# A graph kernel's adjacency build: groups of sixteen destinations, five record columns with a range each

**Trace summary.** The page is one execution under the profiler, slowest core; times in us unless marked ns, Lnnn a source line. Parts: engine busy times, 40 slices in busy tenths (PEclk is TensorE's granted clock), DMA queues, the critical chain, the costliest instruction groups (busy, mean ns, idle before and its releaser), DMA issues. The chain is left out here.

```text
span 4425.3 us, 76827 instructions
## 1 busy us (share of the span) xinstructions
PE 3798.7 (86%) x27371; PEld 2041.9 (46%) x27371; DVE 2825.7 (64%) x6898; ACT 1210.2 (27%) x2648; POOL 2071.1 (47%) x1925
## 2 busy tenths in 40 slices
PE   3777777769999997999999999746999999989995
PEld 1344444435445554444444444433456555555553
DVE  7999999731222212677766666432598877777875
ACT  1555555300110000233333333202522222222221
POOL 0000000266000000678777777702577777777775
PEclk7999999879989997899999999866699998889897
DMA  4212212377425346222222222157832222222222
GB/s 150 55 55 55 55 55 55 119 302 269 163 93 204 139 167 279 69 42 44 43 40 39 39 41 39 22 136 296 287 62 53 46 45 45 45 41 44 49 44 30
DMA packets 344682, 426.54 MB, mean 96 GB/s; under 512 B 247187, under 2 KB 281501, under 8 KB 333033
## 3 DMA queue, kind: packets, MB, share of 16 engines
q1 hardware_dynamic: 233184, 376.11, 25.2%
q0 software_dynamic: 56960, 28.03, 5.8%
q10 hardware_dynamic: 54154, 17.42, 1.8%
HBM read 328.75 MB, written 92.58 MB: 95 GB/s over the span
## 5 line engine op out<-in xcount | busy, mean ns | idle before, releaser
L1401 POOL DMA_INDIRECT rows<-typed_table,ring x720 | 859.1, 1193 | 250.6 <-issue 218.2
L1118 PE MATMUL L_ps<-ring,L_T 128*128 128x448 fp8e4 (+1 forms) x4802 | 691.0, 396 | 72.5 <-DMA ring<-adj 49.7
L482 PE MATMUL cells<-keys,lows 128*128 128x392 f16 x2352 | 536.2, 349 | 193.2 <-DVE keys L464 192.9
L1749 PE MATMUL l_ps_g<-ring,h_part 128*128 128x512 f16 (+1 forms) x2436 | 620.1, 389 | 0.0
L464 DVE TENSOR_SCALAR keys<-iotaC,recs 128x392 f16<-128x392 f16 x2352 | 571.6, 318 | 1.3
L1719 POOL DMA_INDIRECT ring<-typed_table,l_idxA x432 | 480.8, 1113 | 169.5 <-issue 130.4
L1118 PEld LDWEIGHTS L_ps<-ring,L_T 128*128 128x128 f16 (+1 forms) x4802 | 339.0, 107 | 412.5 <-issue 73.2
L1719 POOL DMA_INDIRECT l_rows<-typed_table,l_idxA x400 | 445.0, 1113 | 121.9 <-issue 121.0
L532 ACT ACTIVATE ring<-cells 128x392 fp8e4<-128x392 f32 x784 | 390.0, 498 | 376.6 <-PE cells L482 375.0
L482 PEld LDWEIGHTS cells<-keys,lows 128*128 128x128 f16 x2352 | 279.5, 149 | 445.5 <-DVE keys L464 417.8
L1125 DVE SCALAR_TENSOR_TENSOR L_Y<-L_ps,L_scale,dinvB 128x448 f32<-128x448 f32 x98 | 66.9, 683 | 610.7 <-PE L_ps L1118 610.7
(11 more groups left out here) (254 smaller groups left out, 4461.9 us busy)
## 6 DMA issues: line engine op xcount, KB each, us to landing
ring<-adj SPq DMA_DIRECT2D x71, 2744.0 KB, 10.8
adj<-ring SPq DMA_DIRECT2D x14, 2744.0 KB, 8.9
typed_table<-ring SPq DMA_DIRECT2D x49, 765.0 KB, 5.1
krow<-src_div_row SPq DMA_DIRECT2D x112, 256.0 KB
l_krow<-src_div_row SPq DMA_DIRECT2D x87, 256.0 KB
l_trow<-type_row SPq DMA_DIRECT2D x98, 180.0 KB
attr<-in_he POOLq DMA_DIRECT2D x25, 512.0 KB, 6.3
recs<-edge_records SPq DMA_DIRECT2D x784, 3.0 KB, 1.6
```

The costliest lines, as they stand in the source:

```text
L482: ins = pe.matmul(cells[g % CB][:, 0:COLS], lows[g // QG % 3][:, :, g % QG * KT + j], keys[g % OB][:, j, :], start=j == 0, stop=j == KT - 1)
L1118: ins = pe.matmul(bank[at:at + rows, 0:CH], d["T"][:, k, 0:rows], ring[r][:, k, :], start=n < side, stop=n >= NT - side, tile_position=(0, ...
L1401: r_tok_[g] = r_in[b].by(pool.indirect_dma_start(rows[b][:, j, :], None, t1_dram, bass.IndirectOffsetOnAxis(ap=idxA[:, k * SUP + j:k * SUP ...
L1749: ins = pe.matmul(ps_g[p][:, 0:HE], parts[p][0:m, j, :], hot[b][0:m, j, h * HE:(h + 1) * HE], start=j == 0, stop=j == GJ - 1)
```

**Starting point.**

- time, median of 3 runs: 4426.39 us (4421.64 to 4427.71)
- profiled execution, its own time: 4429.21 us
- span of its profile: 4425.3 us
- VectorE busy in the span: 2825.7 us (64%)
- TensorE busy in the span: 3798.7 us (86%)
- first to last key compare: 85.0 to 839.3 us
- VectorE busy from 330 to 440 us: 108.22 of 110 us

**Computes.**

```python
def gcn_conv(x, src, dst, W, b, n):
    h = x @ W
    deg = jnp.zeros((n,), x.dtype).at[dst].add(1.0) + 1.0
    dinv = jax.lax.rsqrt(deg)
    norm = dinv[src] * dinv[dst]
    agg = jax.ops.segment_sum(h[src] * norm[:, None], dst, num_segments=n)
    agg = agg + h * (dinv * dinv)[:, None]
    return agg + b
...
src, dst = (edge_index[0], edge_index[1])
h = leaky(gcn_conv(x, src, dst, enc_W0, enc_b0, n))
h = leaky(gcn_conv(h, src, dst, enc_W1, enc_b1, n))
...
```

**Change tried.** A group now holds 16 dsts, and its records come as five columns of 128 consecutive records each, so that a column of the record tile covers a short run of the sorted dsts. Each column is compared only with its own range of the group's dsts (`WINDOWS`, in dsts: 6, 9, 10, 8 and 4 wide), 49 cells to a dst. The key changes its order from (group, high part, dst) to (dst, high part). The counts of a group lie in two PSUM banks of 8 dsts each, so a column whose range crosses the middle is multiplied in two parts; there are 3 pairs of banks. One eviction copies both banks and puts the two orders right. The degree columns move into a bank with the degree sums, which adds one wait.

```diff
--- before.py
+++ after.py
@@ -29,16 +29,19 @@
 EPS = 1e-5
 SLOPE = 0.01
 WIN = 64
-GD = 8
+GD = 16
 NG = NP // GD
 GC = CH // GD
-KT = 3
+WINDOWS = ((0, 6), (2, 11), (5, 15), (8, 16), (12, 16))
+KT = len(WINDOWS)
 SLOTS = KT * P
 SUB = 32
 NSUB = -(-EP // (SUB * P))
 COLS = NT * GD
-BG = 8
-QG = 4
+CW = NT * max(b - a for a, b in WINDOWS)
+HD = GD // 2
+BG = 4
+QG = 2
 QT = QG * KT
 NB = NG // BG
 BC = GC // BG
@@ -184,7 +187,7 @@
     bad = sb(life, "bad", [P, 4])
     allones = sb(life, "allones", [P, P])
     goff = sb(life, "goff", [1, NG], I32)
-    iotaC = sb(life, "iotaC", [P, COLS], F16)
+    iotaC = sb(life, "iotaC", [P, CW], F16)
     ones16 = sb(life, "ones16", [P, 32], F16)
     diag = sb(life, "diag", [P, P // 2], FP8)
     spread = sb(life, "spread", [P, P])
@@ -226,7 +229,6 @@
     slin = sb(setup, "slin", [P, ET], I32)
     dlin = sb(setup, "dlin", [P, ET], I32)
     shi = sb(setup, "shi", [P, ET], I32)
-    d8 = sb(setup, "d8", [P, ET], I32)
     dstI = sb(setup, "dstI", [P, ET], I32)
     nextI = sb(setup, "nextI", [P, ET], I32)
     gap = sb(setup, "gap", [P, ET])
@@ -248,7 +250,7 @@
     below = [sb(setup, f"below{j}", [P, NG], F16) for j in range(4)]
     goffF = sb(setup, "goffF", [1, NG])
     zf = sb(setup, "zf", [P, 2 * MROWS * F // P])
-    colsI = sb(setup, "colsI", [P, COLS], I32)
+    colsI = sb(setup, "colsI", [P, CW], I32)
     relT = sb(setup, "relT", [R90, 256])
     relO = sb(setup, "relO", [R90, 256])
     flag = setup.enter_context(nc.psum_tensor("flag", [P, 512], F32))
@@ -273,7 +275,7 @@
     loaded = load(act, W[:, :], t["wpack"])
 
     step(pool, pool.iota(startI[:, :], pattern=[[GD, NG]], base=0, channel_multiplier=0))
-    p_start = step(pool, pool.iota(colsI[:, :], pattern=[[1, COLS]], base=0, channel_multiplier=0))
+    p_start = step(pool, pool.iota(colsI[:, :], pattern=[[1, CW]], base=0, channel_multiplier=0))
     step(pool, pool.iota(iotaPi[:, :], pattern=[[0, 1]], base=0, channel_multiplier=1))
     step(pool, pool.iota(iota128[:, :], pattern=[[1, P]], base=0, channel_multiplier=0, allow_small_or_imprecise_dtypes=True))
     link(pool, pool.memset(I128[:, :], 0.0))
@@ -299,9 +301,7 @@
     step(dve, dve.tensor_scalar(key1I[:, :], slin[:, :], KK - 1, None, ALU.bitwise_and))
     link(dve, dve.tensor_scalar(slin[:, :], slin[:, :], P - 1, None, ALU.bitwise_and))
     step(dve, dve.tensor_copy(rec[:, :, 0], slin[:, :]))
-    link(dve, dve.tensor_scalar(d8[:, :], dlin[:, :], (1 << 13) - GD, None, ALU.bitwise_and))
-    link(dve, dve.scalar_tensor_tensor(gap[:, :], d8[:, :], float(COLS // GD - 1), dlin[:, :], ALU.mult, ALU.add))
-    r_tok = link(dve, dve.scalar_tensor_tensor(rec[:, :, 1], shi[:, :], float(GD), gap[:, :], ALU.mult, ALU.add))
+    r_tok = link(dve, dve.scalar_tensor_tensor(rec[:, :, 1], dlin[:, :], float(NT), shi[:, :], ALU.mult, ALU.add))
     need(sp, r_tok)
     s_recs = Counted(nc, "records_stored")
     s_recs.by(sp.dma_start(rec_dram[0:EP, :].rearrange("(p k) c -> p (k c)", p=P), rec[:, :, :].rearrange("p k c -> p (k c)")), 16)
@@ -394,17 +394,17 @@
     ring = [sb(life, f"ring{r}", [P, NT, CH], FP8) for r in range(RING)]
     dinvB = sb(life, "dinvB", [P, NP])
     build = ExitStack()
-    RB, OB, CB = 4, 4, 5
+    RB, OB, CB = 4, 4, 3
     recs_in = [sb(build, f"recs{i}", [P, BG, KT, 2]) for i in range(RB)]
     lo16 = [sb(build, f"lo16_{i}", [P, BG * KT], F16) for i in range(2)]
     iotaQ = sb(build, "iotaQ", [P, P, QT], F16)
     lows = [sb(build, f"lows{i}", [P, P, QT], F16) for i in range(3)]
-    keys = [sb(build, f"keys{i}", [P, KT, COLS], F16) for i in range(OB)]
+    keys = [sb(build, f"keys{i}", [P, KT, CW], F16) for i in range(OB)]
     part_deg = sb(build, "part_deg", [P, 2 * CH])
     deg_sum = sb(build, "deg_sum", [P, 1])
-    cells = banks(build, "cells", CB)
+    cells = [build.enter_context(nc.psum_tensor(f"cells{i}", [P, 2, 512], F32)) for i in range(CB)]
     degs = build.enter_context(nc.psum_tensor("degs", [P, 512], F32))
-    degN = build.enter_context(nc.psum_tensor("degN", [P, 512], F32))
+    degN = degs[:, CH:CH + NT]
     spreadN = build.enter_context(nc.psum_tensor("spreadN", [P, 512], F32))
     s_in_rec = [nc.alloc_semaphore(f"rec_in{i}") for i in range(RB)]
     s_hot = nc.alloc_semaphore("onehots_made")
@@ -421,7 +421,7 @@
     s_wide = nc.alloc_semaphore("dinv_spread")
     s_widec = nc.alloc_semaphore("dinv_spread_kept")
 
-    DEG_MM, DEG_COPY, DEG_SUM, DEG_ROOT, DEG_INV, DEG_WIDE = 30, 34, 38, 40, 42, (44, 48)
+    DEG_MM, DEG_COPY, DEG_SUM, DEG_ROOT, DEG_INV, DEG_WIDE = 15, 17, 19, 20, 21, (22, 24)
     PT = 2 * CH // P
     WIDE = ((0, 4), (4, PT))
 
@@ -438,8 +438,8 @@
                 goff[0:1, b * BG:(b + 1) * BG], engines=[sp.engine], min_val=0, max_val=EP - SUB,
                 skip_runtime_bounds_check_because="goff was clamped to 0 .. EP - SUB where it was made")
             for i in range(BG):
-                sp.dma_start(recs_in[slot][:, i, :, :].rearrange("p j c -> p (j c)"),
-                             rec_dram[bass.ds(at[i], SLOTS), :].rearrange("(p j) c -> p (j c)", p=P)).then_inc(s_in_rec[slot], 16)
+                sp.dma_start(recs_in[slot][:, i, :, :],
+                             rec_dram[bass.ds(at[i], SLOTS), :].rearrange("(j p) c -> p j c", p=P)).then_inc(s_in_rec[slot], 16)
             if b >= BC + RB and (b - RB) % BC == 0:
                 store_chunk((b - RB) // BC - 1)
         store_chunk(NCH - 1)
@@ -460,8 +460,9 @@
                 dve.tensor_tensor(lows[g // QG % 3][:, :, :], iotaQ[:, :, :], under(lo16[b % 2][:, q * QT:(q + 1) * QT], P), ALU.is_equal)
             if g >= OB:
                 dve.wait_ge(s_cell, g - OB + 1)
-            for j in range(KT):
-                ins = dve.tensor_scalar(keys[g % OB][:, j, :], iotaC[:, :], float(COLS * g), recs_in[slot][:, g % BG, j, 1:2], ALU.add, ALU.is_equal)
+            for j, (a, b) in enumerate(WINDOWS):
+                C = (b - a) * NT
+                ins = dve.tensor_scalar(keys[g % OB][:, j, 0:C], iotaC[:, 0:C], float(COLS * g + NT * a), recs_in[slot][:, g % BG, j, 1:2], ALU.add, ALU.is_equal)
             ins.then_inc(s_hot, 1)
             if c and c % 2 == 0 and gl == DEG_INV:
                 invert_degrees(c // 2 - 1)
@@ -471,6 +472,8 @@
     def invert_degrees(h):
         dve.wait_ge(s_root, h + 1)
         dve.reciprocal(dinvN[:, h * PT:(h + 1) * PT], dinvN[:, h * PT:(h + 1) * PT]).then_inc(s_dinv, 1)
+
+    FIRST, LAST = ([f(j for j, (a, b) in enumerate(WINDOWS) if a < (h + 1) * HD and b > h * HD) for h in range(2)] for f in (min, max))
 
     def count_cells():
         for g in range(NG):
@@ -478,9 +481,13 @@
             pe.wait_ge(s_hot, g + 1)
             if g >= CB:
                 pe.wait_ge(s_evict, g - CB + 1)
-            for j in range(KT):
-                ins = pe.matmul(cells[g % CB][:, 0:COLS], lows[g // QG % 3][:, :, g % QG * KT + j], keys[g % OB][:, j, :],
-                                start=j == 0, stop=j == KT - 1)
+            for j, (a, b) in enumerate(WINDOWS):
+                for h in range(2):
+                    a1, b1 = max(a, h * HD), min(b, (h + 1) * HD)
+                    if a1 < b1:
+                        to = cells[g % CB][:, h, (a1 - h * HD) * NT:(b1 - h * HD) * NT]
+                        ins = pe.matmul(to, lows[g // QG % 3][:, :, g % QG * KT + j], keys[g % OB][:, j, (a1 - a) * NT:(b1 - a) * NT],
+                                        start=j == FIRST[h], stop=j == LAST[h], skip_group_check=True)
             ins.then_inc(s_cell, 1)
             if c and gl == DEG_MM:
                 sum_sources(c - 1)
@@ -499,6 +506,8 @@
         pe.wait_ge(s_diag, c + 1)
         if c:
             pe.wait_ge(s_partc, c)
+        if c >= 2:
+            pe.wait_ge(s_root, c // 2)
         for k in range(NT):
             j = 32 * (k % 4)
             ins = pe.matmul(degs[j:j + 32, 0:CH], ones16[:, :], ring[c % RING][:, k, :], start=k < 4, stop=k >= NT - 4,
@@ -529,8 +538,8 @@
             if gl == 0 and c >= RING:
                 act.wait_ge(s_kept[c % RING], 16 * (c // RING))
                 act.wait_ge(s_part, c - RING + 1)
-            act.activation(ring[c % RING][:, :, gl * GD:(gl + 1) * GD], cells[g % CB][:, 0:COLS].rearrange("p (k d) -> p k d", d=GD),
-                           ACT.Copy, scale=UNIT, saturate=False).then_inc(s_evict, 1)
+            act.activation(ring[c % RING][:, :, gl * GD:(gl + 1) * GD].rearrange("p k (h d) -> p k h d", h=2),
+                           cells[g % CB][:, :, 0:HD * NT].rearrange("p h (d k) -> p k h d", k=NT), ACT.Copy, scale=UNIT, saturate=False).then_inc(s_evict, 1)
             if c and gl == DEG_COPY:
                 copy_parts(c - 1)
             if c and c % 2 == 0:
```

**Estimate beforehand.** The prediction took VectorE to bound the build stage. From 4426 us it took off 137 us for compares and low one-hots and 8 us for the setup, about 4281; it forecast 4282 us, between 4255 and 4350.

**Effect.** Faster: a run takes 3.0% less time than it did.

| | before | after |
|---|---|---|
| time, median of 8 runs each on one chip | 4427.05 us (4418.9 to 4433.92) | 4293.46 us (4290.81 to 4297.84) |
| ratio after/before | | 0.9701, 95% interval 0.969 to 0.9711 |
| span of the profiled execution | 4425.3 us | 4288.9 us |
| first key compare starts | 85.0 us | 82.3 us |
| last key compare starts | 839.3 us | 705.9 us |

The change made the kernel faster by 133.6 us, 3.0%. The two spans differ by 136.4 us, and the table says where: 2.7 us came before the first compare, 130.7 us between the first and the last compare (754.3 against 623.6 us), 2.4 us were lost between the last compare and the first scaled result (30.0 against 32.4 us), and the rest of the kernel, which the change doesn't touch, was 5.4 us shorter, less than the spread of the runs of one kernel. What the 2.4 us are made of stays open.

The account below looks back on a forecast made before the run.

Parts of the forecast that it names:

- The bound: Build of the adjacency chunks, 85 to 840 us: VectorE bounds it, the stage is the sum of VectorE's instructions.
- The sum: Build stage on VectorE: compares 0.28 us and one-hots 0.07 us less per sixteen dsts, over 392 groups 137 us.
- the low one-hots: VectorE in the build, 32 dsts: 1536 to 1280 elements, 954 to about 800-820 ns, 0.07 us less per sixteen.
- the setup: Before the build: 51 threshold compares halve in width, 5 us, and two integer passes go; some 8 us together.
- The feared case: Record loads as 640 8-byte pieces: 24 ns each hides; at 60 ns transfers bind, about 4600 us; slower given 0.11.
- The odd width: Build compare of 441 columns: losing VectorE's fast rate would only eat part of the gain.
- the forecast's limit: ScalarE's eviction of 784 columns at once in the build: at most twice 498 ns, keeping slack.
- That limit: TensorE's seven matmuls per group in the build: under 1.4 us, beneath VectorE's 1.6.

**Why the prediction was right, and where a term was off.**

The kernel became 3.0% faster (4427.05 to 4293.46 us, ratio 0.9701 with a 95% interval of 0.969 to 0.9711) because VectorE, which sets the pace of the build stage, has less to compare. The forecast was 4282 us, between 4255 and 4350, with the same cause.

**The bound was named rightly.** The forecast took the stage as the sum of VectorE's instructions, with TensorE and ScalarE in its shadow. From the first to the last key compare the stage went from 754.3 to 623.6 us, 130.7 us less, and VectorE stayed busy for 107.17 us of 110 in the middle of it. One compare put back in each of the 392 groups, with not a column more, made the stage 51.6 us longer; 539 columns a group put back, with not an instruction more, 55.3 us. Work added to VectorE came out in the stage at its own price, 132 ns an instruction and 0.26 ns a column, so VectorE was still the bound; TensorE waited for the keys 154.0 us in the 600 us from 100 to 700 us, and 138.3 us before the change.

**The sum was right, and it splits into three parts.** The forecast gave a compare 137 ns fixed and 0.27 ns a column, and 137 us in all. VectorE's busy time between the first and the last compare fell from 742.5 to 606.9 us, by 135.6 us. By the busy times with one thing put back, the missing sixth compare is worth 52 us and the 539 missing columns 57 us; the low one-hots went from 954 to 820 ns, 196 times, 26 us more: together 135 us. VectorE's idle time in the stage rose by 4.9 us meanwhile (11.8 to 16.7 us), which leaves the 130.7 us measured. That the larger groups save handoffs and evictions was no part of the forecast, and no part of the gain is left for it: with the windows alone, on groups of eight as before, the stage was already 68.8 us shorter, and between that kernel and the one with groups of sixteen VectorE's busy time fell by 64.6 us, its idle time not at all (14.0 to 16.7 us).

**Missed: a new wait, 6.4 us.** The degrees' inverse roots were scheduled by group number, with the numbers halved for the larger groups. That leaves one group of sixteen between root and inversion where two groups of eight stood; ScalarE takes the root right behind the eviction of a whole group (0.82 us in place of 0.50), and VectorE reaches the inversion first and stands about 1.06 us, six times. In the same stretch before there was no such wait. It accounts for the rise in VectorE's idle time, the smaller gaps having shrunk by some 1.5 us. The forecast didn't price it, though the diff shows the numbers. No other place for the inversion was tried.

**Mis-sized: the setup, 8 us forecast, 2.7 us found at the first key compare.** The threshold compares did get shorter and two integer passes fell away, so that VectorE had the groups' offsets 10 us earlier, but its next instruction needs the packed weights: VectorE waits 9.66 us for their load, and starts at 40.77 us in place of 41.46. Only 0.7 us of that saving got through; the rest of the 2.7 us came later, from two copies fewer and a first batch of records that ended its wait earlier (1.47 us in place of 2.59; it holds four loads in place of eight). The saving was read from one engine's durations, without asking what its next instruction would wait for. The forecast lay 11 us under the result, mainly by these two terms: 6 us in the stage and 5 us ahead of it.

**The feared case was far off.** The strongest way to slower was the records in pieces of 8 bytes: 640 a group, 24 ns each by the rate of another queue, and 60 ns if the transfers were to bind. The traces show 9.2 ns for an added piece, 640/16 x 9.2 = 0.37 us a group of 1.59 us, and with every record loaded twice, at 8.6 ns for a further piece and 59.1% of the engines' time on that queue, the kernel took 4294.62 us, as long as with one load. A mean of a queue whose packets are 322 bytes long on average was a poor yardstick for pieces of 8. The price of 24 ns was 2.6 times too high. The Trainium skill, in DMA: Bandwidth & Descriptors, section Measured, puts the floor of a 4 KB load issued from GpSimd down to its 64 packets, about 10.5 ns each; that divides a transfer's whole span by its packets, which is not one engine's time for a packet, and no run here shows it. The same page of the Trainium skill, section Rules for kernel authors, says that a last dimension that isn't contiguous becomes one descriptor per element, and advises to make it contiguous. Here the last dimension stays contiguous, with the two values of a record, and the step lies one dimension further out; the trace still counts a packet for every 8 bytes, and they cost transfer time that nobody waits for.

**The odd width did not matter.** The compare of 441 columns took 331 ns, between 319 at 392 and 347 at 490 columns, where a straight line from 196 to 490 columns gives 334: no slower rate. The Trainium skill, in VectorE: DVE Perf Modes, section What auto-detection actually checks, lets an odd size keep the two-port rates where source and destination match, and the trace agrees.

**ScalarE and TensorE were sized right.** One eviction of 784 columns, read in another order than it is written, took 825 ns where the forecast's limit was 996; seven matmuls of a group took 1.00 us back to back where it was 1.4 us. That limit was loose: seven at the 226 ns named for an old one are 1.58 us, and only the smaller number of columns brings it under 1.4.

**What to carry to other kernels.**

Where one engine fills a stage, price a reshaping of its work by fixed cost times instructions plus rate times elements, both read from two widths of the same instruction in the trace; here that gave the work saved to 1% (137 for 135.6 us), and the stage's gain to 5%, because a new wait was not in the sum. Sorted input lets each slice be compared against its own range only. The ranges here are fixed numbers, so they hold for dsts that are spread about as evenly as these, 33 edges each on average; the kernel adds up its counts and takes another path when an edge fell outside its range. The scattered load that the slices need cost nothing here, even doubled, with the engines' time on its queue at 59.1%. For a saving ahead of the stage, look first for the next wait of that engine: here 9.66 of 10.3 us saved went into the wait for a load.

**What the runs showed of the hardware that was not expected.**

- A piece of 8 bytes in a load from HBM added 9.2 ns of one transfer engine's time, and 8.6 ns when the number was doubled again; a load of 640 pieces landed in 2.3 us in the median, one of 128 pieces of 24 bytes in 1.6 us.
- On ScalarE an eviction that reads PSUM in steps of 49 values took 825 ns for 784 columns, against 498 ns for 392 in sequence: 327 ns for 392 more columns, 0.83 ns each, the same as between 384 and 512 columns in sequence (485 and 592 ns, two copies that write fp32 where the evictions write fp8).
